# A decoder layer on one core: the last stage with rows turned by DMA, fp16 products throughout, and a group's way up placed between the next group's two wide products

## The edit

Only the third block and what prepares its operands are changed. ScalarE normalizes a tile of rows in place in `Y`, casts it to an fp16 high part, and later scales the normalized rows back to x + h in place; VectorE takes the low part by a subtraction. Both parts lie in `hrow`, and SyncE's queue turns them by DMA into `hT`, as it does with the fp16 high and low parts of the softmax weights. All products take fp16 operands: the query in two passes with high and low weight columns side by side (128 columns), the others in three. The wide product of the learned path has the rows as the stationary operand and 512 moving columns, so that its result has rows on partitions: ScalarE takes it out of PSUM, GpSimd adds the bias (and log_rel to the attention scores), and VectorE multiplies by Wu2 and sums along the row. The order of a group on TensorE is: query, the wide product of tile 0 in three pieces with slot scores and the earlier group's low product between them, the whole way up of the earlier group, the wide product of tile 1. GpSimd's queue stores. `Y` has 8 buffers, and the groups are written out instead of looped. The setup splits the slot keys into fp16 parts as well.

```diff
+DVE_BATCH = 259
+NY = 8
...
+        Y = view(W_X, NY * D).rearrange("p (q d) -> p q d", q=NY)
...
+        hrow = view(W_KT, 2 * D, F16).rearrange("p (t l d) -> p t l d", t=2, l=2)
+        hT = view(W_Q2, 4 * D, F16).rearrange("p (q l k t) -> p q l k t", q=2, l=2, k=KC)
...
-        wT_bank = [quad[6], quad[1]]
-        fin_bank = [banks[4], banks[5], banks[0], banks[1]]
+        fin_bank = [banks[2], banks[7], banks[0], banks[1]]
...
+            def turn_rows(n, t, l):
+                i = TG * n + t
+                sp.wait_ge(hlo_ready if l else hhi_ready, i + 1)
+                if n >= 2:
+                    sp.wait_ge(u_ready, TG * (n - 1))
+                sp.dma_start_transpose(hT[:, n % 2, l, :, t * P:(t + 1) * P], hrow[:, t, l, :])\
+                  .then_inc(h_turned[n % 2], 16)
+            def turn_weights(n, t):
+                sp.wait_ge(w_ready, TG * n + t + 1)
+                if n:
+                    sp.wait_ge(low_mm, n)
+                for l in range(2):
+                    sp.dma_start_transpose(wT[:, l, :, t * P:(t + 1) * P], W16[:, t, l, :]).then_inc(w_turned[t], 16)
+            sp.wait_ge(mm_ready, 32 * B)
+            for t in range(TG):
+                for l in range(2):
+                    turn_rows(0, t, l)
+            for n in range(NG):
+                if n + 1 < NG:
+                    turn_rows(n + 1, 0, 0)
+                    turn_rows(n + 1, 0, 1)
+                    turn_rows(n + 1, 1, 0)
+                turn_weights(n, 0)
+                if n + 1 < NG:
+                    turn_rows(n + 1, 1, 1)
+                turn_weights(n, 1)
...
+            def load(i):
+                if i >= NY:
+                    pool.wait_ge(stored[i % NY], 16 * (i // NY))
+                pool.dma_start(Y[:, i % NY, :], x2_d[i]).then_inc(y_loaded[i % NY], 16)
+            def lift_attention(n, t):
+                pool.wait_ge(att_ready, TG * n + t + 1)
+                pool.tensor_tensor(att[:, t, :], att[:, t, :], lrb, ALU.add).then_inc(attb_ready, 1)
+            def lift_learned(n, t):
+                pool.wait_ge(ue_ready, TG * n + t + 1)
+                pool.tensor_tensor(ue[:, t, :], ue[:, t, :], bu1b, ALU.add).then_inc(ub_ready, 1)
+            def store(n, t):
+                i = TG * n + t
+                pool.wait_ge(fin_used, 8 * n + 4 * t + 4)
+                pool.dma_start(out_r[i], Y[:, i % NY, :]).then_inc(stored[i % NY], 16)
...
+            for n in range(NG + 1):
+                if n:
+                    lift_learned(n - 1, 1)
+                if n < NG:
+                    lift_attention(n, 0)
+                    if 2 <= n < NG - 2:
+                        load(2 * n + 4)
+                        load(2 * n + 5)
+                    lift_attention(n, 1)
+                    lift_learned(n, 0)
+                if n:
+                    store(n - 1, 0)
+                    store(n - 1, 1)
...
+            def normal_rows(i):
+                act.wait_ge(y_loaded[i % NY], 16 * (i // NY + 1))
+                y = Y[:, i % NY, :]
+                nc.scalar.activation(y, y, ACT.Identity, bias=tab[:, 4, i:i + 1], scale=tab[:, 1, i:i + 1])\
+                    .then_inc(h32_ready, 1)
+            def rows_high(i):
+                act.wait_ge(h32_ready, i + 1)
+                if i >= TG:
+                    act.wait_ge(h_turned[(i // TG - 1) % 2], 64 * ((i // TG - 1) // 2 + 1))
+                nc.scalar.activation(hrow[:, i % TG, 0, :], Y[:, i % NY, :], ACT.Copy).then_inc(hhi_ready, 1)
+            def rows_back(i):
+                act.wait_ge(hlo_ready, i + 1)
+                y = Y[:, i % NY, :]
+                nc.scalar.activation(y, y, ACT.Identity, bias=tab[:, 0, i:i + 1], scale=tab[:, 3, i:i + 1])\
+                    .then_inc(y_ready, 1)
+            def learned_over(n, t):
+                i = TG * n + t
+                act.wait_ge(u_ready, i + 1)
+                if n:
+                    act.wait_ge(lc_ready, i - 1)
+                nc.scalar.activation(ue[:, t, :], banks[3 + t], ACT.Copy, scale=uns3[:, 0:1]).then_inc(ue_ready, 1)
+            def gelu(n, t):
+                act.wait_ge(ub_ready, TG * n + t + 1)
+                nc.scalar.activation(ue[:, t, :], ue[:, t, :], ACT.Gelu_apprx_tanh).then_inc(gelu_ready, 1)
+            def query_high(n):
+                act.wait_ge(q_ready, n + 1)
+                if n:
+                    act.wait_ge(sc_ready, TG * n)
+                nc.scalar.activation(q16[:, 0, :], banks[2][:, 0:TG * P], ACT.Copy, scale=2.0 ** -9)\
+                    .then_inc(qh_ready, 1)
+            def attention_over(n, t):
+                act.wait_ge(sc_ready, TG * n + t + 1)
+                if n:
+                    act.wait_ge(nmx_ready, TG * (n - 1) + t + 1)
+                nc.scalar.activation(att[:, t, :], banks[6], ACT.Copy, scale=sscl[:, 1:2]).then_inc(att_ready, 1)
...
+            act.wait_ge(tab_ready, B)
+            act.wait_ge(mm_ready, 32 * B)
+            for i in range(TG):
+                normal_rows(i)
+                rows_high(i)
+            nc.scalar.activation(logv, tab[:, 2, :], ACT.Ln, bias=onesf[:, 0:1]).then_inc(log_ready, 1)
+            for i in range(TG):
+                rows_back(i)
+            for i in range(TG, 2 * TG):
+                normal_rows(i)
+            act.wait_ge(m16_hi, 1)
+            nc.scalar.activation(m16[:, :, 0, :], m1, ACT.Copy, scale=scl3[:, 5:6]).then_inc(m16_hi, 1)
+            for n in range(NG + 1):
+                if n:
+                    learned_over(n - 1, 1)
+                if n + 1 < NG:
+                    rows_high(TG * (n + 1))
+                if n < NG:
+                    query_high(n)
+                if n:
+                    gelu(n - 1, 1)
+                    low_high(n - 1)
+                if n + 1 < NG:
+                    rows_high(TG * (n + 1) + 1)
+                if n < NG:
+                    attention_over(n, 0)
+                if n:
+                    gate(n - 1)
+                if n < NG:
+                    expo(n, 0)
+                    attention_over(n, 1)
+                    expo(n, 1)
+                    learned_over(n, 0)
+                    gelu(n, 0)
+                if n + 1 < NG:
+                    for t in range(TG):
+                        rows_back(TG * (n + 1) + t)
+                if n + 2 < NG:
+                    for t in range(TG):
+                        normal_rows(TG * (n + 2) + t)
...
+            def query(n):
+                pe.wait_ge(h_turned[n % 2], 64 * (n // 2 + 1))
+                if n:
+                    pe.wait_ge(ql_ready, n)
+                if n >= 2:
+                    pe.wait_ge(fin_used, 8 * (n - 2) + 5)
                 for k in range(KC):
+                    for l in range(2):
+                        last = nc.tensor.matmul(banks[2][:, 0:TG * P], WQ[:, k, :], hT[:, n % 2, l, k, :],
+                                                start=k == 0 and l == 0, stop=k == KC - 1 and l == 1)
+                last.then_inc(q_ready, 1)
+            def slot_scores(n, t):
+                pe.wait_ge(ql_ready, n + 1)
+                if n or t:
+                    pe.wait_ge(rs_ready, TG * n + t)
+                    pe.wait_ge(att_ready, TG * n + t)
                 for r in range(2):
+                    for j, (lq, lk) in enumerate(((0, 0), (1, 0), (0, 1))):
+                        last = nc.tensor.matmul(banks[5 + r], q16[:, lq, t * P:(t + 1) * P], SK[:, r, lk, :],
+                                                start=j == 0, stop=j == 2)
                 last.then_inc(sc_ready, 1)
+            def learned(n, t, a, z):
+                if a == 0 and n:
+                    pe.wait_ge(ue_ready, TG * (n - 1) + t + 1)
+                for k in range(a, z):
+                    for j, (lh, lw) in enumerate(((0, 0), (0, 1), (1, 0))):
+                        last = nc.tensor.matmul(banks[3 + t], hT[:, n % 2, lh, k, t * P:(t + 1) * P],
+                                                WT[:, k // 4, lw, k % 4, :], start=k == 0 and j == 0,
+                                                stop=k == KC - 1 and j == 2)
+                if z == KC:
+                    last.then_inc(u_ready, 1)
+            def low_values(n):
                 for t in range(TG):
+                    pe.wait_ge(w_turned[t], 32 * (n + 1))
+                if n:
+                    pe.wait_ge(fin_used, 8 * (n - 1) + 6)
                 for c in range(SC):
+                    for j, (lm, lw) in enumerate(((0, 0), (0, 1), (1, 0))):
+                        last = nc.tensor.matmul(banks[7][:, 0:TG * P], m16[:, c, lm, :], wT[:, lw, c, :],
+                                                start=c == 0 and j == 0, stop=c == SC - 1 and j == 2)
                 last.then_inc(low_mm, 1)
+            def finish(n, i):
+                t, s = i // 4, i % 4
                 pe.wait_ge(low_ready, n + 1)
+                if n and i in (2, 3):
+                    pe.wait_ge(fin_used, 8 * n + i - 3)
```

(150 more changed lines are left out.)

398 lines of the change are left out of this document (112 added, 286 removed).

## What the kernel has to compute

```python
h = _layernorm(x)                                   # hidden_states, (2, 1024, 2048)
query = h @ Wq.T                                    # to 64
rq, rk = query @ Wr.T, aux_keys @ Wr.T              # to 48
router = einsum('bsr,nr->bsn', rq, rk) / sqrt(48) + log_rel      # 512 slots
_, top_idx = top_k(router, 8)
attn = einsum('bsd,bskd->bsk', query, aux_keys[top_idx]) / sqrt(64) + log_rel[top_idx]
w = softmax(attn)
aux_out = einsum('bsk,bskh->bsh', w, aux_values[top_idx]) @ Wvd.T @ Wvu.T   # 2048 -> 128 -> 2048
norm_var = log1p(var(h)) / (mean(log1p(var(h))) + 1e-6)
learned = (gelu(h @ Wu1.T + bu1) @ Wu2.T + bu2)[..., 0]          # Wu1 is (512, 2048)
u = clip(norm_var * 0.5 + sigmoid(learned) * 2.5, 0, 5)
gate = sigmoid(gate_w1 * clip((u - 0.5) / 1.5, 0, 1) + gate_bias)
gate = where(gate < 0.05, 0, gate)
x = x + h + gate[..., None] * aux_out
```

## Baseline

| | |
|---|---|
| time, median of 3 (lowest to highest) | 1290.63 us (1287.84 to 1291.49) |
| the profiled execution's own time | 1286.22 us |
| its span in the profile | 1284.6 us |
| TensorE, VectorE, ScalarE, GpSimd busy over the span | 82%, 71%, 39%, 9% |
| of 1060 to 1100 us, in the third block: TensorE, VectorE, ScalarE, GpSimd busy | 38.87, 24.60, 11.98, 10.28 us |
| granted TensorE clock in that stretch | 1.00 |
| granted TensorE clock over the span | 0.945 |

### One profiled run, no edit

How to read it: one execution, slowest core, us unless ns; L and a number is a source line. 1 busy time by engine, 2 the same in 40 slices (tenths; PEclk the granted TensorE clock), 3 DMA queues, 4 the chain that set the end, 5 groups by cost and what they waited for, 6 DMA issues and landing times.

```text
span 1284.6 us, 19534 instructions
## 1 busy us (share of the span) xinstructions
PE 1052.6 (82%) x6836; PEld 637.3 (50%) x6864; DVE 908.9 (71%) x1696; ACT 502.2 (39%) x657; POOL 121.0 (9%) x79
## 2 busy tenths in 40 slices
PE   1055999998688860799999779884899999999997
PEld 0053555554443330455555334332777777786774
DVE  4496778779889968686787988986554655646644
ACT  0306664655632201756556562210233233233321
POOL 0171000000000000000000000000603023112200
PEclk9986999999899985899999989997799999999999
DMA  9940000025015760000003313547212113111102
GB/s 323 305 203 1 1 1 1 1 74 189 2 67 201 265 229 27 1 1 2 1 1 134 129 37 130 199 182 297 83 49 115 79 70 131 65 65 65 65 33 99
DMA packets 48041, 126.06 MB, mean 98 GB/s; under 512 B 8208, under 2 KB 8208, under 8 KB 41556
## 3 DMA queue, kind: packets, MB, share of 16 engines
q1 hardware_dynamic: 28560, 73.93, 15.6%
q0 software_dynamic: 4384, 33.04, 6.6%
q10 hardware_dynamic: 15012, 18.01, 4.1%
HBM read 85.38 MB, written 39.59 MB: 97 GB/s over the span
## 4 chain that ended last, share of the span: by engine, by line
PE 54%; DVE 22%; issue 10%; ACT 7%; ACTq 4%; DMA 2%; DVEq 1%; SPq 0%
PE bank L791 15%; PE bank L686 11%; PE bank L700 11%; PE bank L733 9%; DVE arena L1006 3%; ACTq L443 2%; DVE arena L1073 2%; PE bank L671 2%; PE bank L782 2%; DVE arena L1278 2%; ACT arena L509 1%; DVE arena L1121 1%; PE bank L799 1%; PE bank L827 1%; DMA x_spill<-arena 1%
## 5 line engine op out<-in xcount | busy, mean ns | idle before, releaser
L733 PE MATMUL bank<-arena 128*128 128x512 bf16 x996 | 226.8, 383 | 11.6 <-DVE arena L1121 9.7
L791 PE MATMUL bank<-arena 128*128 128x256 f16 (+1 forms) x1920 | 225.6, 275 | 1.1 <-ACT arena L588 0.4
L791 PEld LDWEIGHTS bank<-arena 128*128 128x128 f16 (+1 forms) x1920 | 191.8, 101 | 31.5 <-issue 9.3
L686 PE MATMUL bank<-arena 128*128 128x512 f16 (+3 forms) x1152 | 198.9, 327 | 7.3 <-DVE arena L1040 6.2
L700 PE MATMUL bank<-arena 128*128 128x512 f16 x864 | 197.0, 379 | 8.2 <-DVE arena L1059 8.2
L733 PEld LDWEIGHTS bank<-arena 128*128 128x128 bf16 x1024 | 99.0, 99 | 132.7 <-DVE arena L1121 15.0
L686 PEld LDWEIGHTS bank<-arena 128*128 128x128 f16 x1152 | 104.1, 98 | 99.1 <-DVE arena L1040 9.1
L700 PEld LDWEIGHTS bank<-arena 128*128 128x128 f16 x864 | 82.8, 98 | 105.5 <-DVE arena L1059 12.5
L1006 DVE BATCH_NORM_STATS2 arena<-arena 128x6 f32<-128x512 f32 x192 | 127.1, 690 | 8.7 <-issue 3.9
L509 ACT ACTIVATE arena<-arena 128x2048 f32<-128x2048 f32 x32 | 66.5, 2090 | 100.2 <-DVE arena L1006 62.6
L575 ACT ACTIVATE arena<-bank 128x512 f16<-128x512 f32 x64 | 38.1, 596 | 155.3 <-PE bank L782 97.4
(11 more groups left out here) (192 smaller groups left out, 1297.3 us busy)
## 6 DMA issues: line engine op xcount, KB each, us to landing
arena<-in_ctx_dram SPq DMA_DIRECT2D x32, 1024.0 KB, 5.0
arena<-x_spill POOLq DMA_DIRECT2D x16, 1024.0 KB, 6.9
out_dram<-arena SPq DMA_DIRECT2D x16, 1024.0 KB, 3.9
arena<-in_x_dram SPq DMA_DIRECT2D x6, 2048.0 KB, 18.8
x_spill<-arena ACTq DMA_DIRECT2D x6, 2048.0 KB, 7.3
arena<-in_L_ffn_Wu_dram SPq DMA_DIRECT2D x4, 1024.0 KB, 10.1
arena<-in_x_dram SPq DMA_DIRECT2D x4, 1024.0 KB, 11.9
wu_split<-arena POOLq DMA_DIRECT2D x4, 1024.0 KB, 10.2
```

Of the source, the lines that this page charges most:

```text
L686: last = nc.tensor.matmul(SB[k % 2][:, 0:n], KT[:, lk, c, s * P:(s + 1) * P], QT[:, lq, c, a:a + n], start=c == 0 and i == 0, stop=c == DC ...
L733: last = nc.tensor.matmul(SB[t % 2], q1T[:, t, k, :], Q2[:, s % 2, k, :], start=k == 0, stop=k == KC - 1)
L791: last = nc.tensor.matmul(bank[0:m, 0:TG * P], w, hT[:, q, lh, k, :], start=k == 0 and i == 0, stop=k == KC - 1 and i == 2)
```

## Expected

TensorE was taken to bound the third block before, and a loop of ScalarE waiting for VectorE after. Groups -60, start +10 and clock +7 gave some 43 us faster: 1247 us, between 1222 and 1296.

## Measured

The edit saved 2.9% of the run time.

The kernel after the change takes 1252.75 us (median of 4 runs, 1248.65 to 1256.36) against 1289.43 us (median of 4, 1287.84 to 1291.49): a ratio of 0.9714 with a 95% interval of 0.9677 to 0.975, so 37 us or 2.9% faster.

The account below looks back on a forecast made before the run.

Parts of the forecast that it names:

- The saving on TensorE: Third block: TensorE keeps 35 us of work a group and alone would give back 10 us a group.
- The loop: Third block, one query's cast to the next: ScalarE's fixed order, waiting for VectorE, binds first at about 39.6 us a group.
- the first term: Start of that path from one query's cast to the next: scores, low product and casts, 4.4 us.
- all the others together: Rest of that path: choosing, gate, additions, weights, second choice, exponential to gelu, long passes, copy and cast.
- one sum for the block: Third block: idle TensorE time may lower the clock and cost 5 to 10 us; 7 in the total.
- The eight groups: Third block: five full groups win 6 us each, the first and last two about 30 together; -60 in the total.
- The start: First group of the third block: some 10 us later, as ScalarE's passes and DMA turns precede any product in a row.
- The end: After the last group's products, up to the last stores: the prediction gave no term for any change here.
- The sum: Whole kernel: -60 + 10 + 7, some 43 us faster.
- The strongest way to slower: Third block: DMA turns take over 46 us a group in one queue; about 1400 us at 60; slower's chance 0.16.

## Looking back

### Why the forecast of 43 us less came near the 37 measured, and where TensorE's 10 us a group went

**The main cause.** Before, TensorE set the pace of the third block, busy in 38.87 of 40 us, with 45.8 us a group. The change takes the fp32 work off it and leaves 33.3 us a group at full clock, but a group comes every 40.8 us. What sets that pace is a loop through ScalarE and VectorE: ScalarE casts the next group's query only after two passes of 2048 columns back to x + h, two normalizing passes, a copy and a high pass, and TensorE waits 4.7 us a group for it. With that one cast moved ahead of the normalizing passes the kernel took 1228.7 us in place of 1252.75, at 36.3 us a group; without the passes back to x + h (that output is h + gate * aux) it took 1217.4 us, at 34.5 us a group. Neither edit touched TensorE's or the DMA queues' work.

**The saving on TensorE, forecast at 10 us a group and not forecast to be had in full.** That held. At full clock the trace has 3.5 us for the query, 20.7 for the wide product, 2.6 for the scores, 1.3 for the low product and 5.2 for the way up, 33.3 in all; the forecast had 35. The balance of a group closes: 33.3 of work, 4.7 of wait and 2.8 for steps at less than full clock make 40.8 us.

**The loop, forecast at 39.6 us.** The mechanism was right and the size 1.2 us short. From one cast of the query to the next (1076.34 to 1117.19 us) the first term, scores, low product and casts, takes 7.0 us in place of the 4.4 put in, and all the others together 33.9 in place of 35.2; the two errors partly cancel. The steps were priced at full clock, and the clock was put in as one sum for the block, 5 to 10 us. It is a term of this loop: behind the wait the granted clock is 0.50, and the scores and the low product, which lie on the loop, take 2.7 and 2.8 us in place of 1.5 each. Filling the wait with 4.3 us of useless products kept the clock at 1.00, brought the pace to 38.2 us and the kernel to 1239.05 us. So the lower clock costs 2.6 us a group in five groups, 13 us in all, more than the 5 to 10 of the forecast. The Trainium skill has the two levels in TensorE: Matmul & The Clock Gate, "Part 1: The HAM clock gate": an idle array falls to 1.2 GHz, a busy one gets 2.4. The trace agrees, with 0.50 behind the wait of 4.7 us and 1.00 in the two us ahead of it.

**The eight groups, forecast at 60 us less before the clock and 53 with it.** 51.1 us were measured. Five groups at 40.8 us give 25, and the first, second and eighth (29.4, 35.2, 34.8 us), which miss part of the loop, give the rest. The forecast had five groups win 6 us each, and they won 5; it had the first and the last two as the short ones, and it is the first two and the last.

**The start, forecast 10 us later because ScalarE's passes and the turns stand in a row.** The size came out (10.6 us in the profiled executions) and the reason was wrong, so that this step was right by luck. From the end of the second block's statistics to the first product it is 34.0 us, against 21.4 before (888.33 to 909.77). With the loads of tiles 4 to 7 held back until the first rows are turned (and three small broadcasts sent earlier), it is 20.5 us, with the same passes and the same four turns in a row. The row of passes and turns costs nothing against the fp32 turns; the turns were late because 4 MB of loads that nobody needed yet, and with them the broadcasts, shared the DMA engines with them. Holding the loads back lowered the kernel's median by 8.2 us and not by 13.6: 3.8 us went into the second group, which took that much longer, and the rest is within the scatter of the executions.

**The end, which the forecast left unchanged.** This step was missing: it is 8.5 us longer. Of these, 4.4 come from the last stores, now issued by GpSimd: 9.2 us from VectorE's last addition to the end, and 4.7 us with only the last group's stores given back to SyncE. The rest lies ahead of that: the low product starts 7.4 us after the last wide product in place of 5.2 (from the last weights to that product it is 4.5 us with turns by DMA, and 1.7 with TensorE's), and the way up takes 7.8 us in place of 5.4, at a granted clock of 0.66 in the mean of 1235 to 1242 us. These two were read from the trace, not tested.

**The sum.** Against the 32 us by which the profiled executions differ, the forecast of 43 is 11 us too much: 1.9 from the eight groups, 0.6 from the start and 8.5 from the end, the step that was missing. Against the medians it is 6 us, and the 5 between them are the scatter of single executions, so that the forecast looks closer than its steps were.

**The strongest way to slower, turns by DMA that take over 46 us a group.** It did not come: a turn of 512 KB lands 4.3 us after its issue (median), one of 128 KB 3.2 us, and a fifth turn of 512 KB a group left the kernel faster, at 1243.9 us.

What stays open: the share of the three broadcasts in the late start, and why a wait of 2.9 us, and one of 3.7, lowered the clock in one group and not in another.

### What to carry to other kernels

When work moves off the engine that bounds a stage, write down the loop of the next engine in its static order, and look for a short instruction that releases others and stands behind long ones that release nobody soon: here 0.36 us in the wrong place cost 24 us. A wait of TensorE can be paid twice, once as idle time and once at half clock in what follows: 4.7 and 2.6 us a group here. And look at the two ends: prefetches that start before the first operands are turned made the first product 13.6 us late (together with three small broadcasts; 8.2 us of the kernel's time), and the queue that issues the last store cost 4.4 us.

### What the runs showed of the hardware

- With 20 useless products in TensorE's wait a group came every 38.2 us in place of 40.8, because the granted clock stayed at 1.00 in place of 0.50 behind the wait; the kernel was 14 us faster.
- A wait of 3.7 us in front of the same six products ended at half clock in one kernel (2.74 us for them) and at full clock in another (1.47 us).
- An additional turn by DMA ahead of the one that the query waits for made the kernel 9 us faster: TensorE's waiting time moved ahead of the query in whole or in part, and in three of five groups the products on the loop kept the full clock.
- The last store of 1 MB ends the execution 9.2 us after VectorE's last addition from GpSimd's queue and 4.7 us after it from SyncE's.
- A turn of 512 KB took up to 21.7 us to land while 4 MB of loads and three broadcasts were under way, up to 14.6 us with these loads held back and the broadcasts sent earlier, and 4.3 us in the median of all turns.
